# Reordering VectorE's work inside one batch of an attention pipeline

### What is the reference?

```python
xn = layernorm(x)                      # x: 32 batches x 256 tokens x 128
# attention: 16 heads of 8, causal, relative positions clipped at +-2
scores = (Qh @ Kh.T + einsum(Qh, rel_k[idx])) / sqrt(8)
attn   = softmax(where(causal, scores, -1e9))
s      = (attn @ Vh + einsum(attn, rel_v[idx])) @ W_o + b_o
# eight experts, two chosen per token
g      = silu(sum over the two chosen of relu(xn @ w1 + b1) @ w2 + b2)
out    = x + s * g
```

### What does the change do?

Four pieces of DVE's work change place. The reciprocal and the quotient of the second token tile (`out_step(1, 2)` and `(1, 3)`) leave the end of the pass and stand in the first step of the next pass, for the batch that is then two behind. The denominators go from the fifth step to the second. The two products `prod` go from the fifth and sixth step to the second and fifth. No operation is added or taken away.

```diff
-                def out_step(t, step):
+                def out_step(t, step, k=-1):
-                    n, v, hn, _ = at(-1)
+                    n, v, hn, _ = at(k)
...
-                        if t == 0 and on[-3]:
+                        if t == 0 and on[k - 2]:
                             dve.wait_ge(oT_ps, n - 1)
...
                     if s == 0 and on[0]:
                         for i in (3, 4, 5):
                             row_max_step(0, 1, i)
+                    if s == 0 and on[-2]:
+                        out_step(1, 2, -2)
+                        out_step(1, 3, -2)
                     if s == 1 and on[2]:
                         near_scores()
+                    if s == 1 and on[3]:
+                        near_product(0)
+                    if s == 1 and on[0]:
+                        near_denominator()
...
-                    if s == 4 and on[0]:
-                        near_denominator()
                     if s == 4 and on[-1]:
                         out_step(0, 3)
                     if s == 4 and on[-2]:
                         projected()
-                    if s >= 4 and on[3]:
-                        near_product(s - 4)
+                    if s == 4 and on[3]:
+                        near_product(1)
                 for i in range(3):
                     if on[1]:
                         row_max_step(1, 1, i)
                     if on[1] and i == 1:
                         near_differences()
-                    if on[-1]:
+                    if on[-1] and i < 2:
                         out_step(1, i)
-                if on[-1]:
-                    out_step(1, 3)
```

### What did one profiled run look like?

How to read it: one execution, slowest core, us unless ns; L and a number is a source line. 1 busy time by engine, 2 the same in 40 slices (tenths; PEclk the granted TensorE clock), 3 DMA queues, 4 the chain that set the end, 5 groups by cost and what they waited for, 6 DMA issues and landing times. The chain is left out here.

```text
span 1006.9 us, 22186 instructions
## 1 busy us (share of the span) xinstructions
PE 823.8 (82%) x7638; PEld 665.0 (66%) x7638; DVE 693.8 (69%) x1665; ACT 503.6 (50%) x920; POOL 551.7 (55%) x839
## 2 busy tenths in 40 slices
PE   2761588999999999999998999837999999999900
PEld 2760465767666666666666766516999999999900
DVE  6558268888888888888888898714555555555547
ACT  1120346777777777767776776612333333333311
POOL 1500237767777777667766776612555555555510
PEclk9997569999999999999999999967999999999955
DMA  9920545666656565656565666353222222222789
GB/s 226 196 74 0 109 109 142 172 156 155 172 139 172 139 168 149 172 129 171 145 172 141 162 159 176 77 158 99 74 74 71 73 66 73 71 71 68 214 217 294
DMA packets 205143, 136.07 MB, mean 135 GB/s; under 512 B 69944, under 2 KB 186328, under 8 KB 205056
## 3 DMA queue, kind: packets, MB, share of 16 engines
q1 hardware_dynamic: 141696, 86.76, 35.2%
q10 hardware_dynamic: 52480, 25.89, 9.6%
q0 software_dynamic: 10880, 22.30, 7.7%
HBM read 81.20 MB, written 52.50 MB: 133 GB/s over the span
## 5 line engine op out<-in xcount | busy, mean ns | idle before, releaser
L787 ACT ACTIVATE probs<-ps_exp 128x1024 f32<-128x1024 f32 x192 | 196.6, 1024 | 135.3 <-PE ps_exp L1146 82.9
L949 DVE TENSOR_REDUCE far_top<-ps_max 128x4 f32<-128x1024 f32 (+1 forms) x192 | 234.0, 1219 | 37.2 <-PE ps_max L1132 19.3
L1371 POOL DMA_INDIRECT outputs_dram<-y_sb,slots x144 | 156.0, 1084 | 145.5 <-DVE y_sb L1466 121.2
L759 POOL DMA_INDIRECT slots_dram<-stage,stage_pos x128 | 125.7, 982 | 62.1 <-issue 55.5
L1407 PEld LDWEIGHTS ps_y<-w_cur,hT 128*128 128x128 f32 x1152 | 139.8, 192 | 3.7
L1407 PE MATMUL ps_y<-w_cur,hT 128*128 128x128 f32 x1152 | 140.1, 275 | 0.0
L1395 PE MATMUL ps_h<-xT,w_cur 128*128 128x256 f32 x576 | 138.3, 384 | 0.5 <-ACT xT L1422 0.5
L1395 PEld LDWEIGHTS ps_h<-xT,w_cur 128*128 128x128 f32 x576 | 105.2, 193 | 12.4 <-ACT xT L1422 0.9
L1429 ACT ACTIVATE hT<-ps_h,w_cur 128x256 f32<-128x256 f32 x144 | 60.4, 470 | 100.7 <-PE ps_h L1395 100.7
L1126 PE MATMUL ps_max<-k_st,q_st 113*128 113x256 bf16 x512 | 80.3, 281 | 12.8 <-DVE far_top L949 9.8
L723 POOL TENSOR_TENSOR pv_near<-near_v,p_near 128x128 f32<-128x128 f32 x192 | 71.0, 403 | 26.9 <-ACT p_near L860 26.5
(11 more groups left out here) (161 smaller groups left out, 1492.4 us busy)
## 6 DMA issues: line engine op xcount, KB each, us to landing
parts_dram<-parts ACTq DMA_DIRECT2D x64, 384.0 KB, 6.1
q_st<-parts_dram SPq DMA_DIRECT2D x64, 192.0 KB
k_st<-parts_dram SPq DMA_DIRECT2D x64, 192.0 KB
slots<-slots_dram SPq DMA_DIRECT2D x72, 129.0 KB, 2.2
stage<-xn_dram SPq DMA_DIRECT2D x64, 128.0 KB, 2.4
q_st<-parts_dram SPq DMA_DIRECT2D x64, 96.0 KB
k_st<-parts_dram SPq DMA_DIRECT2D x64, 96.0 KB
xn_dram<-xn_chunk SPq DMA_DIRECT2D x16, 256.0 KB, 5.8
```

The lines of the kernel that those rows point to most:

```text
L759: nc.gpsimd.indirect_dma_start(xd, bass.IndirectOffsetOnAxis(ap=stage_pos[:, t, s:s + 1], axis=0), stage[:, s, t, :], None).then_inc(scatt ...
L787: nc.scalar.activation(probs[s][:], ps_exp[:], ACT.Exp, scale=RS).then_inc(exp_done, 1)
L949: nc.vector.tensor_reduce(far_top[:, t, w * g:w * g + w], ps_max[:].rearrange("p (h k) -> p h k", h=w), AX.X, ALU.max).then_inc(max_rd, 1)
L1371: nc.gpsimd.indirect_dma_start(yd, bass.IndirectOffsetOnAxis(ap=slots[u][:, t, E:].bitcast(U32), axis=0), y_sb[u][:, t, :], None).then_inc ...
```

### How fast was the old version?

| what | value |
|---|---|
| time, median of 3 | 1010.87 us (1009.66 to 1017.23) |
| time of the profiled execution; its span | 1008.66 us; 1006.9 us |
| busy share of the span: PE, DVE, ACT, POOL | 82%, 69%, 50%, 55% |
| start of the fifth `far_top` reduction in three successive batches | 466.67, 483.06, 499.45 us |
| one `far_top` reduction (L949), mean of 161 between 200 and 640 us | 1218 ns |
| one reciprocal `rden` (L999), mean of 54 | 240 ns |
| one of the six GpSimd products `pv_near` (L723), mean of 192 | 403 ns |

### What was predicted before the run?

TensorE and VectorE, both nearly full, bound attention by waiting for each other; of 0.53 us of seam waits 0.3 us a pass, times 32, saves about 10 us: 1001 us, range 991 to 1012.

### Faster or slower?

Faster: a run takes 0.68% less time than it did.

The kernel with the change took 1002.52 us (median of 9 runs, 998.49 to 1007.62), the kernel before in the same comparison 1008.94 us (9 runs, 1006.25 to 1017.23). The ratio is 0.9932 with a 95% interval of 0.9904 to 0.9961: 6.4 us less. The execution whose profile is shown took 1007.62 us (span 1005.8 us). That is the slowest of the nine, so its span must not be set against the 1006.9 us of before; its stretches can be.

A forecast was written before the change was run, and what follows sets the result against it.

The forecast's parts named there:

- VectorE waits early in a pass, TensorE late: Attention passes of 16.39 us: VectorE waits 1.45 us before near scores and third reduction; TensorE 0.53 us late and at the seam.
- 1.25 us of VectorE's work: Product 0.47, reciprocal 0.24, quotient 0.29, denominators 0.25 us move into the first two steps, where 1.45 us of waits can hold them.
- two waits of TensorE: At the seam: 0.28 us for the sixth reduction, 0.25 us for row maxima behind the first reduction's casts; both can go.
- The reason given for taking less than the whole: At the seam TensorE has its own queue and transferred row maxima may come last: 0.3 us taken of 0.53 us.
- 0.3 us by 32 passes: Over all attention passes, a gain of 0.3 us each, times 32, gives about 10 us.
- The rival: Early steps: GpSimd's products stretch four moved operations by 0.4 us; perhaps 0.4 us a pass reaches TensorE; about 1024 us, chance 0.09.

### Why the prediction came out as it did

The main cause, stated outright: in the kernel before, TensorE waits twice at the seam between two passes for a reduction on VectorE (for the sixth before the first block of scores, and for the first before the second block), and both reductions stand behind small operations in VectorE's queue. With that small work out of the way TensorE reaches its exponent block (the scores computed once more, for the exponential) 0.46 us sooner in a regular pass; then its near scores have to wait for ScalarE's copies of the query and key projections, and 0.29 us are left: a regular pass fell from 16.39 to 16.10 us. With the denominators alone moved, an operation of 0.25 us, it is 16.11 us.

- **Where the kernel waits.** The prediction said that VectorE waits early in a pass, TensorE late, and that 1.25 us of VectorE's work can be moved into the early waits. That held. VectorE's wait before its third reduction fell from 16.2 to 1.2 us between 200 and 640 us, and TensorE's before the first block from 7.7 to 0.3 us.
- **The gain of a pass.** The prediction named two waits of TensorE, 0.28 us before the first block and 0.25 us before the turn of the row maxima, together 0.53 us a pass, and took 0.3 us of them. A gain of 0.29 us came, but by another sum, so that the agreement is in part luck. In the passes compared TensorE gained 0.17 us at the first block and 0.28 us more by the turn of the row maxima. Of these, 0.19 us (0.27 us in every other pass) came already at the second block, whose wait for the first reduction the prediction did not count; the turn itself gave 0.09 us at most. Most of the 0.25 us there was idle time of the weight loader, and 0.21 us of idle time still stand there after the change, though the turn then starts 0.53 us after the second block instead of 0.62 us. Of the 0.46 us at the exponent block ScalarE took 0.17 us back: the near scores started 0.14 us after its second copy had ended, 0.10 us later than TensorE's own queue asked, and ran 0.07 us longer. The reason given for taking less than the whole, that TensorE has its own work there or that the row maxima then come last, missed for regular passes. With the projections and their copies ahead of other work the near scores no longer waited for ScalarE, and undisturbed passes took 15.84 us. Only then did the row maxima come last, by DMA, in about every third pass, and the total time stayed at 1002.38 us.
- **Which part pays.** The prediction added the four moved operations into one sum, as if each gave its share. They don't add up: the denominators alone give 0.28 us a pass, the products alone 0.22 us, the quotient alone 0.22 us, products and quotient together 0.22 us, all of them 0.29 us. Products and quotient leave the 0.24 us of waiting before the first block as it was, because the work ahead of the sixth reduction stays as long: the second product takes the place of the first there, and reciprocal and quotient stood behind it. They end the wait before the second block instead, and either of them alone is enough for that: the weight loader's 12.2 us there, between 200 and 640 us, fell to 1.5 us with the quotient alone and to 2.1 us with the products alone. The denominators stood ahead of the sixth reduction.
- **From passes to the total.** The prediction multiplied 0.3 us by 32 passes, about 10 us; 6.4 us were measured. This is the step that was mis-sized. The regular gain holds for the last 27 intervals between batches, 0.29 us times 27 or 7.8 us, and against it stands a slower start: in a second recording of the whole change the first four intervals take 64.7 us against 62.5 us, with TensorE at 1.2 GHz from 140 to 152 us, where the kernel before already has a mean granted clock of 0.82. That leaves about 5.6 us as an estimate. Single recordings differ from it by their long passes: over all 31 intervals the second one gains 7.0 us on the kernel before and the first one only 2.4 us. What makes the start slower isn't settled, since one kernel that moves the products too, without the denominators, started in 62.5 us. That 1002.52 us lies so near the forecast of 1001 us is in part luck as well: the forecast was counted from 1010.87 us, and the kernel before took 1008.94 us in the comparison.
- **The rival.** The feared stretching beside GpSimd happened, but mostly to another operation: the moved products grew only from 473 to 503 ns on average. The row maxima after the third reduction, not moved themselves, now start after GpSimd's product instead of just ahead of it, and took 0.61 us instead of 0.17 us in the passes looked at. TensorE lost nothing by it there: the next reduction came 11.31 us after the sixth block, both here and with the denominators alone moved, where the row maxima took 0.18 us. In the shorter passes with the projections first it did reach TensorE: in each of the nine long passes the row maxima took 1.07 us or more, and TensorE's turn of the quotients came at least 0.27 us late.

### What carries over to other kernels?

In a ring of engines with in-order queues, look for the operation that the other engine waits for, and count only what stands ahead of it in its queue: 0.25 us in the right place gave nearly as much as 1.25 us in four places, because another engine capped the latter. Before adding up what several moves may bring, look for the next engine that would hold the same instruction; here it was ScalarE, and behind it a DMA and a stretched operation of VectorE. A wait of the weight loader is not yet a wait of the matmuls: see how much later the matmul itself starts. A gain per pass is not yet a gain times passes: the first passes, and the clock in them, have to be looked at by themselves.

### What was not expected of the hardware?

Two instructions of different engines swapped their order by a tenth of a microsecond, and one became 0.44 us longer. GpSimd's product and DVE's row maxima, first in the kernel before, then after the change:

```profile
478.08 0.17 DVE L962 TENSOR_TENSOR row_max<-far_top,near_top 128x16 f32<-128x16 f32 x1
478.10 0.76 POOL L733 TENSOR_TENSOR prod<-qk 128x256 f32<-128x256 f32 x1
```

```profile
478.95 0.73 POOL L733 TENSOR_TENSOR prod<-qk 128x256 f32<-128x256 f32 x1
479.10 0.61 DVE L962 TENSOR_TENSOR row_max<-far_top,near_top 128x16 f32<-128x16 f32 x1
```

When DVE began 0.02 us first, it took 0.17 us. When GpSimd began 0.15 us first, DVE's operation ended at 479.71, 0.03 us after GpSimd's (479.68). The Trainium skill, page "SBUF — State Buffer", section "Who interferes with whom", says that a DVE instruction with two inputs in SBUF contends with a GpSimd instruction that reads SBUF, that the ports the two share are an exclusive lock, and that the order of issue decides which one is blocked. These two orders agree with it: DVE's operation was stretched where it came second, and ended with GpSimd's.

The other surprise is how regular the passes are: between 178 and 391 us all thirteen intervals of the kernel before lie between 16.30 and 16.41 us. That is why changes of 0.1 us a pass can be read from single traces, while the times of whole runs spread over 9 us.
